# NF4 levels as three clipped streams with GpSimd taking part, and a directly built first stack section, in a fused attention and FFN layer on eight cores

## What was changed

Codes are first run through the inner Prelu on ScalarE; GpSimd then clips the codes in place to two bounds, into float32; two Prelu passes read the clipped codes, so ScalarE makes four passes for a tile where it made five. VectorE adds two streams where it added three, and the step with offset and scales stays. The queries and keys of the first stack section are copied from the parts straight into the stack (queries on SyncE's queue, keys on ScalarE's), and sections 2 and 3 are loaded as one. The loads of codes 1 to 5 wait for later events. The numbers of passes and steps ahead of each piece are new, and the unused warm-up code, which ran zero matmuls and one fill, is gone.

```diff
 
-LEFT, LEFT_CAP = (0.030487611889839172, -0.037679598336378725, 6.695809703766736), 0.06459139227374394
-MIDDLE, MIDDLE_CAP = (0.05105003625154495, -0.2710863789235289, 1.1688131066282494), 0.12584417439354112
-RIGHT, RIGHT_CAP = (0.2672054123878479, -3.859346392005538, 0.21535957741091466), -0.10217161402091923
-BASE_A = (1.0, -8.0848167445541, 0.46958222148828105)
-BASE_B = (0.1027945876121521, -0.2610227929361102, 0.8286632838669912)
-OFFSET = 0.21100902145062433
+CLIP = (2.84773036768772, 12.381385730804615)
+FALLING, FALLING_CAP = (-0.02321428805589676, 0.20159522638256164, 0.758691674511172), -0.034167897
+RISING, RISING_CAP = (-0.016752712428569794, 0.11410235374020353, 1.8442271352019182), 0.041146945
+BASE_A = (1.0, -1.2200215033786426, 2.272468416491855)
+BASE_B = (0.2770431637763977, -3.4891030461457766, 0.48256160750841276)
+OFFSET = 0.8777243318036199
...
         block = ctx.enter_context(nc.Block())
 
-        NTERM, NSTEP, NBUF = 5, 3, 4
-
-        BUF_BASE, BUF_LEFT, BUF_MIDDLE, BUF_RIGHT = range(NBUF)
-        FREED_BY = (2, 0, 1, 2)
-
-        def slot(n, buf):
-            return ring[:, (NBUF * n + buf) % NSLOT, :]
-
-        def slot_free(engine, n, buf):
-            m = NBUF * n + buf - NSLOT
+        NTERM, NSTEP = 4, 2
+
+        TERMS = [("inner", 0), ("outer", 0), ("falling", 0)]
+        for n in range(NB):
+            TERMS += [("inner", n + 1)] * (n + 1 < NB) + [("rising", n)]
+            TERMS += [("outer", n + 1), ("falling", n + 1)] * (n + 1 < NB)
+        TERM_N = {term: n + 1 for n, term in enumerate(TERMS)}
+
+        TAKEN = [term for term in TERMS if term[0] != "outer"]
+        PLACE = {term: n for n, term in enumerate(TAKEN)}
+        FREED_BY = {"falling": 1, "inner": 2, "rising": 2}
+
+        def slot(n, term):
+            return ring[:, PLACE[term, n] % NSLOT, :]
+
+        def slot_free(engine, n, term):
+            m = PLACE[term, n] - NSLOT
             if m >= 0:
-                engine.wait_ge(step_d, NSTEP * (m // NBUF) + FREED_BY[m % NBUF] + 1)
+                was, tile = TAKEN[m]
+                engine.wait_ge(step_d, NSTEP * tile + FREED_BY[was])
+
+        def made(engine, n, term):
+            engine.wait_ge(term_d, TERM_N[term, n])
+
+        def clipped(n):
+            return w_all[:, n, :]
 
         def weights_done(engine, n):
             engine.wait_ge(scaled_d, n + 1)
 
+
+        SECTIONS = (slice(0, SEC_G), slice(SEC_G, 2 * SEC_G), slice(2 * SEC_G, G))
+        N_GROUPS = (SEC_G, SEC_G, G - 2 * SEC_G)
+        STACK_DMAS = (3 * SEC_G, 3, 3)
         NMAX = 3 * G
         SEC_MAX = NMAX // NSEC
...
-            for part, done in enumerate((part_h, part_m, part_l)):
+
+            row = 0
+            for part, (done, copies) in enumerate(((part_h, 3), (part_m, 2), (part_l, 1))):
                 sp.wait_ge(done, 1)
+                for g in range(SEC_G):
+                    sp.dma_start(q_stack[row:row + copies * HD, g, :],
+                                 q_parts[g * HD:(g + 1) * HD, part, :].unsqueeze(1).to_broadcast(
+                                     [HD, copies, QC])).then_inc(q_in[0], 16)
+                row += copies * HD
+            for part in range(3):
                 sp.dma_start(t["q_scr"][part, :, :, :].rearrange("d g n -> g d n"), q_parts[:, part, :]).then_inc(q_stored, 16)
             for part, done in enumerate((part_h, part_m, part_l)):
                 sp.wait_ge(done, 3)
                 sp.dma_start(t["k_scr"][:, part, :, :].rearrange("d g n -> g d n"), k_parts[:, part, :]).then_inc(k_stored, 16)
 
-            sp.wait_ge(q_stored, 48)
-            for s in range(NSEC):
-                groups = slice(s * SEC_G, (s + 1) * SEC_G)
+            def load_queries(s):
...
-                    sp.dma_start(q_stack[row:row + copies * HD, groups, :],
-                                 t["q_scr"][part, :, groups, :].rearrange("d g n -> d (g n)").unsqueeze(1).to_broadcast(
-                                     [HD, copies, SEC_G * QC])).then_inc(q_in[s], 16)
+                    sp.dma_start(q_stack[row:row + copies * HD, SECTIONS[s], :],
+                                 t["q_scr"][part, :, SECTIONS[s], :].rearrange("d g n -> d (g n)").unsqueeze(1).to_broadcast(
+                                     [HD, copies, N_GROUPS[s] * QC])).then_inc(q_in[s], 16)
                     row += copies * HD
-                if s == 0:
-                    sp.wait_ge(k_stored, 48)
+
+            def load_keys(s):
                 row = 0
                 for parts in (3, 2, 1):
 
-                    sp.dma_start(k_stack[row:row + parts * HD, groups, :],
-                                 t["k_scr"][:, 0:parts, groups, :].rearrange("d c g n -> d c (g n)")).then_inc(k_in[s], 16)
+                    sp.dma_start(k_stack[row:row + parts * HD, SECTIONS[s], :],
+                                 t["k_scr"][:, 0:parts, SECTIONS[s], :].rearrange("d c g n -> d c (g n)")).then_inc(k_in[s], 16)
                     row += parts * HD
 
-            for s in range(NSEC):
-
+            def load_maxima(s):
                 sp.wait_ge(nm_l, s + 1)
                 for c in range(MROWS):
                     sp.dma_start(
                         q_stack[STACK + c:STACK + c + 1, SEC_G * s:SEC_G * (s + 1), :].rearrange(
                             "a g (b q) -> a (g b) q", q=P),
                         neg_max[:, c, :]).then_inc(mrow_in[s], 16)
+
+            sp.wait_ge(q_stored, 48)
+            load_queries(1)
+            sp.wait_ge(k_stored, 48)
+            load_keys(1)
+            load_maxima(0)
+            load_queries(2)
+            load_keys(2)
+            for s in range(1, NSEC):
+                load_maxima(s)
             sp.wait_ge(ln_x, 2)
             sp.dma_start(t["out"], x1[:]).then_inc(out_d, 16)
...
 
-                if n == 1:
-                    pool.wait_ge(wq_in, 16)
-                elif n == 2:
-                    pool.wait_ge(x_in[0], 16)
-                elif n == 3:
-                    pool.wait_ge(x_in[2], 16)
-                elif n == 4:
-                    pool.wait_ge(x_in[3], 16)
+                if n in (1, 2):
+                    pool.wait_ge(x_in[KC - 1], 16)
+                elif n in (3, 4):
+                    pool.wait_ge(k_in[0], 16 * STACK_DMAS[0])
                 elif n == 5:
-                    pool.wait_ge(part_l, 3)
+                    pool.wait_ge(k_in[1], 16 * STACK_DMAS[1])
                 elif n >= 6:
-                    pool.wait_ge(term_d, NTERM * (n - AHEAD + 1))
+                    made(pool, n - AHEAD, "rising")
                 if n >= 14:
                     pool.wait_ge(v_proj, 2)
...
 
-            AHEAD = 4
+            def clip(n):
+                made(pool, n, "inner")
+                pool.tensor_scalar(clipped(n), codes(n), CLIP[0], CLIP[1], ALU.max, ALU.min).then_inc(clip_d, 1)
+
+            AHEAD, CLIP_BEHIND = 4, 3
             load_codes(0)
             pool.memset(eps[:], EPS).then_inc(consts, 1)
             pool.memset(v_ones[:, :, :, HD:32], 1.0).then_inc(consts, 1)
+            clip(0)
             ready = 0
             for n in range(1, NB):
+                if n == 3:
+                    clip(1)
+                if n > AHEAD:
+                    clip(n - CLIP_BEHIND)
                 load_codes(n)
                 if n == 10:
...
-                        pool.wait_ge(k_in[0], 48)
+                        pool.wait_ge(k_in[1], 48)
+                    if n == NB - 1 and m - ready < CLIP_BEHIND:
+                        clip(NB - CLIP_BEHIND + m - ready)
                     load_scales(m)
                 ready += SCALES_WITH[n]
                 if n == 14:
...
                 a, b, alpha = which
                 act.activation(of, source, ACT.Prelu, bias=b, scale=a, alpha=alpha).then_inc(term_d, 1)
 
-            def base_inner(n):
+            def inner(n):
                 act.wait_ge(codes_in[n], 16)
-                slot_free(act, n, BUF_BASE)
-                stream(n, slot(n, BUF_BASE), codes(n), BASE_A)
-
-            def left(n):
-                slot_free(act, n, BUF_LEFT)
-                stream(n, slot(n, BUF_LEFT), codes(n), LEFT)
-
-            def base_outer(n):
-                act.wait_ge(term_d, NTERM * n + 1)
-                stream(n, slot(n, BUF_BASE), slot(n, BUF_BASE), BASE_B)
-
-            def middle(n):
-                slot_free(act, n, BUF_MIDDLE)
-                stream(n, slot(n, BUF_MIDDLE), codes(n), MIDDLE)
-
-            def right(n):
-                slot_free(act, n, BUF_RIGHT)
-                stream(n, slot(n, BUF_RIGHT), codes(n), RIGHT)
-
-            STREAMS = (base_inner, left, base_outer, middle, right)
+                slot_free(act, n, "inner")
+                stream(n, slot(n, "inner"), codes(n), BASE_A)
+
+            def outer(n):
+                made(act, n, "inner")
+                stream(n, slot(n, "inner"), slot(n, "inner"), BASE_B)
+
+            def falling(n):
+                act.wait_ge(clip_d, n + 1)
```

(104 more changed lines are left out.)

## The computation

```python
def _L0_attn_ref(x, Wq, Wkv, Wo, bo):          # t = 1024, D = 512
    q = jnp.dot(x, Wq).reshape(b, t, H, HD).transpose(0, 2, 1, 3)
    kv = jnp.dot(x, Wkv).reshape(b, t, G, 2, HD).transpose(2, 3, 0, 1, 4)
    ...
    scores = jnp.where(causal[None, None], -jnp.inf, jnp.einsum('bhqd,bhkd->bhqk', q, k))
    weights = jax.nn.softmax(scores * (1.0 / HD ** 0.5), axis=-1)
    ...
    return jnp.dot(ctx, Wo) + bo

def dequant_nf4(q, absmax, shape):
    w = NF4_CODE[q.reshape(-1)]                # 16 levels, -1.0 ... 1.0
    return (w.reshape(-1, 64) * absmax[:, None]).reshape(shape)

def _L0_ffn_ref(x, ...):                       # M = 1792
    g = jnp.einsum('bsh,mh->bsm', x, Wg)
    u = jnp.einsum('bsh,mh->bsm', x, Wu)
    return jnp.einsum('bsm,hm->bsh', jax.nn.silu(g) * u, Wd)

x = _layernorm(x + _L0_attn_ref(x, Wq, Wkv, Wo, bo))
x = _layernorm(x + _L0_ffn_ref(x, ...))
```

## The kernel as it stood

| what | value |
|---|---|
| time, median of 3 runs (lowest to highest) | 198.03 us (197.01 to 198.44) |
| the profiled execution's own time, and its span | 195.22 us, 193.4 us |
| spans of the 8 cores | 187.9 to 193.4 us |
| granted TensorE clock, mean by core | 0.757 to 0.815 |
| busy: TensorE, VectorE, ScalarE, GpSimd | 129.7, 141.3, 135.4, 28.3 us |
| VectorE busy from 94 to 124 us of the span | 29.04 of 30 us |
| VectorE busy from 160 to 184.5 us | 22.87 of 24.5 us |
| first score round begins | 67.7 us |
| first FFN matmul begins | 134.1 us |
| chain that ended last, by engine | PE 32%, VectorE 26%, DMA 24%, ScalarE 6% |

### One profiled run, no edit

How to read it: one execution, slowest core, us unless ns; L and a number is a source line. 1 busy time by engine, 2 the same in 40 slices (tenths; PEclk the granted TensorE clock), 3 DMA queues, 4 the chain that set the end, 5 groups by cost and what they waited for, 6 DMA issues and landing times.

```text
span 193.4 us, 2613 instructions; the slowest of 8 cores (187.9 to 193.4 us)
## 1 busy us (share of the span) xinstructions
PE 129.7 (67%) x1006; PEld 68.9 (36%) x1006; DVE 141.3 (73%) x157; ACT 135.4 (70%) x156; POOL 28.3 (15%) x52
## 2 busy tenths in 40 slices
PE   0099795004894099999987865364999998474770
PEld 0093394001331055554655443112444465121220
DVE  1005656678979069988899999949958888999943
ACT  2029859999218275947859999899795899999100
POOL 3011200103300000622202132220220240111000
PEclk9999999755555555555799999666699999969699
DMA  7799993465899600698933605443514429333001
GB/s 129 213 333 330 240 193 124 101 212 135 245 256 283 175 3 4 118 324 317 311 130 112 221 12 208 154 138 141 217 48 169 176 72 396 118 114 108 0 0 54
DMA packets 10289, 32.09 MB, mean 166 GB/s; under 512 B 1508, under 2 KB 2180, under 8 KB 10148
## 3 DMA queue, kind: packets, MB, share of 16 engines
q0 software_dynamic: 6480, 23.60, 37.5%
q1 hardware_dynamic: 3796, 8.32, 16.6%
HBM read 30.44 MB, written 1.44 MB: 165 GB/s over the span
## 4 chain that ended last, share of the span: by engine, by line
PE 32%; DVE 26%; DMA 24%; issue 7%; ACT 6%; SPq 3%; DVEq 0%
PE ps L775 13%; DMA xT_sb<-xT 7%; DMA w_all<-codes 6%; DVE w_all L474 6%; DVE ring L456 6%; DVE ring L462 6%; ACT ring L311 5%; DMA q_stack<-neg_max 5%; PE ps L690 4%; PE ps L708 4%; DMA k_stack<-k_scr 4%; PE ps L654 3%; DMA k_scr<-k_parts 3%; PE ps L735 2%; PE ps L799 2%
## 5 line engine op out<-in xcount | busy, mean ns | idle before, releaser
L311 ACT ACTIVATE ring<-w_all 128x1024 f32<-128x1024 int32 x84 | 84.3, 1061 | 24.3 <-DMA w_all<-codes 22.9
L456 DVE SCALAR_TENSOR_TENSOR ring<-ring 128x1024 f32<-128x1024 f32 x21 | 27.2, 1293 | 21.8 <-ACT ring L311 21.8
L404 ACT ACTIVATE probs<-ps 128x1024 f32<-128x1024 f32 (+1 forms) x24 | 20.8, 900 | 12.3 <-PE ps L690 12.3
L775 PE MATMUL ps<-w_all,x1T 128*128 128x512 f32 (+1 forms) x64 | 27.1, 582 | 1.9 <-ACT x1T L427 1.9
L468 DVE SCALAR_TENSOR_TENSOR w_all<-ring 128x1024 f32<-128x1024 f32 x21 | 25.7, 1224 | 1.9
L462 DVE SCALAR_TENSOR_TENSOR ring<-ring 128x1024 f32<-128x1024 f32 x21 | 25.7, 1223 | 1.7
L474 DVE SCALAR_TENSOR_TENSOR w_all<-w_all,scales_sb 128x1024 f32<-128x1024 f32 x21 | 25.3, 1218 | 0.7 <-DMA scales_sb<-scales 0.7
L550 DVE TENSOR_REDUCE row_max<-ps 128x1 f32<-128x1024 f32 (+2 forms) x24 | 22.5, 950 | 3.8 <-PE ps L660 3.5
L654 PE MATMUL ps<-k_stack,q_stack 96*128 96x512 bf16 (+1 forms) x32 | 14.5, 506 | 15.5 <-DMA k_stack<-k_scr 15.5
L690 PE MATMUL ps<-q_stack,k_stack 115*128 115x64 bf16 (+8 forms) x120 | 17.2, 286 | 11.2 <-DMA q_stack<-neg_max 7.4
L278 POOL DMA_DIRECT2D w_all<-codes x21 | 12.2, 582 | 76.7 <-ACT ring L311 44.1
(11 more groups left out here) (62 smaller groups left out, 107.5 us busy)
## 6 DMA issues: line engine op xcount, KB each, us to landing
w_all<-codes POOLq DMA_DIRECT2D x21, 512.0 KB, 6.4
scales_sb<-scales POOLq DMA_DIRECT2D x21, 512.0 KB, 4.8
xT_sb<-xT SPq DMA_DIRECT2D x4, 512.0 KB, 15.0
wq_sb<-wq SPq DMA_DIRECT2D x1, 1024.0 KB, 8.4
wo_sb<-wo POOLq DMA_DIRECT2D x1, 1024.0 KB, 10.8
k_scr<-k_parts SPq DMA_DIRECT2D x3, 256.0 KB
k_stack<-k_scr SPq DMA_DIRECT2D x4, 192.0 KB, 6.7
wkv_sb<-wkv SPq DMA_DIRECT2D x1, 512.0 KB, 11.8
```

What stands on the lines that cost most here:

```text
L311: act.activation(of, source, ACT.Prelu, bias=b, scale=a, alpha=alpha).then_inc(term_d, 1)
L404: act.activation(probs[:, g % 2, ROUND_AT[i]:ROUND_AT[i] + ROUND_N[i]], ps[:, bank:bank + 2, :].rearrange("p a n -> p (a n)")[:, 0:ROUND_N ...
L456: dve.scalar_tensor_tensor(slot(n, BUF_BASE), slot(n, BUF_LEFT), LEFT_CAP, slot(n, BUF_BASE), ALU.min, ALU.add).then_inc(step_d, 1)
L775: mm = pe.matmul(ps[:, 2 * (s % 2) + which, 0:w], x1T[:, c, :], w_all[:, n, c0:c0 + w], start=c == 0, stop=c == KC - 1)
```

## Expected

Three stretches: start waiting on key parts, attention with VectorE nearly full and extra ScalarE passes and clips, FFN then bounded by TensorE. 198 - 14 + 20 - 10 = 194 us, range 186 to 203.

## Measured

Run time went up by 8.3%.

The changed kernel takes 213.68 us (median of 4 runs, 213.25 to 215.11) against 198.24 us before in the same comparison: ratio 1.083, interval 1.073 to 1.093. It is 8% slower, outside the range of the prediction. The profiled execution took 213.25 us, its span is 211.5 us. The kernel before was run again in each comparison (medians of 197.1 to 198.2 us), and ratios and intervals are of runs in the faster of the program's two states alone, so they differ a little from the quotients of the medians.

A forecast was written before the change was run, and what follows sets the result against it.

The forecast's parts named there:

- The price of the clip: GpSimd in the attention: about twelve clips at some 1.4 us each, after its one earlier arithmetic operation of 1.36 us.
- charged clips to VectorE: First scores to FFN input: most of about twelve clips meet a VectorE sum, costing VectorE 12 us or more.
- its way to slower: Clips of 2.5 us or more block sums: 21 cost VectorE over 50 us against 26 us removed; about 203 us; slower 0.22.
- The attention lost twice the forecast: First scores to FFN input: extra ScalarE passes, VectorE steps and clips; 20 us lost.
- the 22 extra ScalarE passes and 8 extra VectorE steps: Attention: 55 ScalarE passes for 33, 23 us more against about 15 us idle; 39 VectorE steps for 31, 10 us more.
- The start: Up to the first score round: earlier key parts and a free queue bring first scores to about 53 us, 14 us gained.
- a free queue: Start: codes out of ScalarE's way and their loads delayed; with key parts at about 25 us, 14 us gained.
- the FFN gained less: FFN: with 21 VectorE steps left of 38, TensorE bounds it at about 49 us for 59 us, 10 us gained.

## Looking back

### Why the prediction was wrong

The kernel went from 198.2 to 213.7 us, where 194 us was predicted, because GpSimd's clip of a 128x1024 tile takes 3.62 us and takes turns with ScalarE's passes. With the clip cut to 64 of 1024 columns and all else kept, the kernel took 186.1 us.

**The price of the clip: the term that failed.** The prediction put 1.4 us on a clip, from the one GpSimd operation of the kernel before, a sum of two 128x512 tiles in 1.36 us. The clip has twice the columns and applies two operations to each: 3.62 us where it met nothing, 3.85 us on average, 80.8 us over 21 tiles. A clip of 512 columns took 1.91 us, one with one operation 2.76 us. Even scaling by columns would have given 2.7 us; the prediction took the price over as it stood and gave no reason. The GPSIMD Engine Reference of the Trainium skill (3.1, Elementwise) has a best case of 1.8 cycles an element at 1.2 GHz, by its own example 512 elements in 769 ns, and 2.6 cycles for `tensor_tensor`; an estimate from the first would be 1.5 us for 1024 columns and from the second 2.2 us. The trace does not agree with either for this clip: 3.62 us, and 2.76 us with one operation.

**Where the cost lands: the mechanism that failed.** The prediction charged clips to VectorE, 12 us or more in the attention, and its way to slower, a clip of 2.5 us or more that blocks a sum each time, gave 203 us; how 203 us follows was not said. The clip was that long, but the sums lost little. In the changed kernel's timeline, VectorE and then GpSimd:

```profile
104.18 1.33 DVE L521 SCALAR_TENSOR_TENSOR w_all<-w_all,scales_sb 128x1024 f32<-128x1024 f32 x1
105.44 1.21 DVE L509 SCALAR_TENSOR_TENSOR ring<-ring 128x1024 f32<-128x1024 f32 x1
...
103.41 3.62 POOL L317 TENSOR_SCALAR w_all<-w_all 128x1024 f32<-128x1024 int32 x1 [0.43 <-ACT ring L350]
```

A scaling and a sum ran while one clip did, at 1.33 and 1.21 us. The 63 sums and scalings took 81.9 us together, 76.9 us had each taken the 1.22 us of an undisturbed one: 5 us lost in the whole kernel, against 90 us in which VectorE was idle (211.5 less 121.1). The cost landed on ScalarE, which reads what the clip writes: 37.5 us of waits for clips, 23.1 us of them between the first scores and the FFN, where 5.6 us were left with 64 columns. The exponentials of the attention stand behind those passes in ScalarE's order. The attention (first scores to FFN) took 106.5 us with full clips and 84.9 us with 64 columns; the FFN 53.5 and 47.3 us. TensorE's granted clock in the attention was 0.73 of full speed before, 0.61 with full clips and 0.68 with 64 columns, and its busy time there 51.6, 56.9 and 52.5 us; by this estimate its slower matmuls account for at most some 5 of the 40 us that the attention lost.

**The turns were not seen.** The diff showed them: the clip of a tile waits for its inner pass, and that pass stood behind the falling pass of the tile before, which waits for that tile's clip. So clip and two passes add up to 5.75 us and more for each tile. With the inner pass moved one place forward the kernel took 201.2 us, 12.5 us less; the same move with 64 columns clipped gained nothing (187.4 against 186.1 us). One long wait is no such turn: the load of a tile's scales stood ahead of a clip in GpSimd's order and waited 11.2 us for VectorE, and ScalarE waited 8.6 us for that clip (9.0 and 4.9 us with 64 columns). What this wait costs by itself was not tried.

**The attention lost twice the forecast, and the schedule had its share.** The forecast was 20 us lost, 12 us of them to clips on VectorE, so 8 us to the 22 extra ScalarE passes and 8 extra VectorE steps. The measured loss was 40.1 us: 106.5 us for 66.4 us. With 64 columns clipped, where little of the clips is left, it still took 84.9 us, 18.5 us more than before, so the schedule was priced at less than half. One reading behind the 8 us was off: ScalarE was taken to have 15 us idle in that stretch, and its busy time of 54.6 of 66.4 us leaves 11.8 us. In the run with 64 columns ScalarE was busy for 74.8 of the 84.9 us. How much of the 18.5 us is ScalarE's and how much VectorE's was not separated.

**The start came out as forecast, in part by luck; the FFN gained less.** The first scores were forecast at 53 us, 14 us earlier than before, from key parts ready at about 25 us and a free queue; they came at 51.5 us. The key parts were ready only at 29.4 us (36.6 us before). What made up for it was the way behind them: the rows of the maxima had taken 9 us to land after their last issue, and now the first score round began 1.2 us after it. The FFN was forecast at 49 us, bounded by TensorE, 10 us less; it took 53.5 us for 59.3 us before, and 47.3 us with 64 columns clipped, so the forecast holds without the clips. The spans of the profiled executions add up: with 64 columns 193.4 - 15.4 + 18.5 - 12.0 = 184.5 us (start, attention, FFN); full clips add 21.6 us in the attention and 6.2 us in the FFN, and the start is 0.8 us shorter: 211.5 us.

**What mattered little.** The last two stack sections landed at 65 us, and TensorE waited 12.1 us for them. Loading them ahead of the first row maxima took the wait away and left the time at 213.7 us. ScalarE's nine passes and VectorE's six sums ahead of the second exponentials had covered most of it; the attention got 2.4 us shorter and the start 3 us longer, as the maxima's rows now stood behind the loads. The prediction had not counted this wait; by this run it is worth some 2 to 3 us in the changed kernel. What the directly built first section is worth by itself, apart from the later code loads, was not tried.

### What to carry to other kernels

Before moving elementwise work to an idle engine, price it on that engine with the same columns and the same number of operations, then follow one tile around the loop: if the new engine waits for a pass that stands behind its own last result in another engine's order, the two durations add, and a low busy share on every engine is how this can look afterwards. Look also at what else stands ahead of the new work in its engine's order: here a load that waited for a third engine. Put the pass that feeds the slow step ahead of the one that uses its last result. To tell a cost of length from a cost of order, shorten the operation and keep every wait.

### What the hardware showed

A clip on GpSimd and a VectorE sum of two tiles meet less than one meeting in the kernel before had suggested. There a GpSimd sum of two tiles (1.36 us) stretched a VectorE sum from 1.23 to 2.78 us. Here a sum was stretched only when it began in about the first microsecond of a clip (up to 1.8 us where the clip itself had been held up), and a clip that began during a sum was itself lengthened. Changed kernel, VectorE, then GpSimd:

```profile
57.73 1.23 DVE L515 SCALAR_TENSOR_TENSOR w_all<-ring 128x1024 f32<-128x1024 f32 x1
58.88 2.06 DVE L509 SCALAR_TENSOR_TENSOR ring<-ring 128x1024 f32<-128x1024 f32 x1
...
96.56 1.23 DVE L515 SCALAR_TENSOR_TENSOR w_all<-ring 128x1024 f32<-128x1024 f32 x1
...
58.68 3.75 POOL L317 TENSOR_SCALAR w_all<-w_all 128x1024 f32<-128x1024 int32 x1 [1.32 <-ACT ring L350]
...
96.78 4.49 POOL L317 TENSOR_SCALAR w_all<-w_all 128x1024 f32<-128x1024 int32 x1 [0.87 <-ACT ring L350]
```

The sum at 58.88 took 0.84 us more than 1.22; the clip at 96.78, begun 0.22 us into a sum that ended at 97.79, took 0.87 us more than 3.62. Every sum that began more than 1.2 us after the start of an undelayed clip took 1.20 to 1.23 us. SBUF — State Buffer of the Trainium skill (SBUF: two separate sides) says that a VectorE instruction with two SBUF inputs and a GpSimd instruction that reads SBUF contend and that the one that comes first holds the shared pair for its whole length. That they contend, the trace shows; for the whole length it does not for these sums: they went through the last two thirds of a clip at full speed. The measurement decides, and why the clip lets go is open. It does not let go for everything:

```profile
55.14 1.04 DVE L583 CAST neg_max<-neg_rest 8x128 bf16<-8x128 f32 x1
...
52.48 3.62 POOL L317 TENSOR_SCALAR w_all<-w_all 128x1024 f32<-128x1024 int32 x1 [0.87 <-ACT ring L350]
```

This small conversion on VectorE takes 0.21 us when it meets nothing. Begun 2.66 us into a clip, it took 1.04 us and ended 0.08 us after the clip. Another, begun 3.18 us into a clip, took 0.52 us and also ended 0.08 us after it, while one begun 0.96 us into a clip took 0.21 us. When such an instruction is held was not worked out.
